# Turning the rounded hidden tile by a transposing DMA instead of TensorE, in a quantised FFN kernel

### Which function is being tuned?

```python
w = cond_weights[conditions]                       # (128, 32, 32)
y = einsum('bct,bcd->bdt', x, w)                   # x: (128, 32, 256) f32
def act_quant(x):                                  # per row of the last axis
    scale = 127 / clip(max(abs(x), axis=-1), 1e-5)
    return clip(round(x * scale), -128, 127) / scale
def weight_quant(w):
    scale = 1 / clip(mean(abs(w)), 1e-5)
    return clip(round(w * scale), -1, 1) / scale
h = gelu_tanh(act_quant(y) @ weight_quant(w1).T)   # w1: (1024, 256)
out = x + act_quant(h) @ weight_quant(w2).T        # w2: (256, 1024)
```

### What was edited?

For tiles 1 to 25 SyncE issues a transposing DMA from `g_int` into a new SBUF buffer `g_turned`, and ScalarE converts from there, three steps after the gelu instead of two. Tile 0 and tiles 26 to 31 are still turned by TensorE; GpSimd converts tile 25. TensorE's step becomes: turn and mix a pair, multiply up, multiply down. The odd sums stand in the second half of `gt_ps`, so two waits fall away. VectorE takes the maximum of a tile before the result of an older one, GpSimd computes `o_scale` a tile later, and x is loaded two tiles at a time instead of four.

```diff
+    POOL_COPY = TILES - 7
+        g_turned = sb("g_turned", [P, RING, HK // 2, P], I16)
...
-        odd_sums = yt_ps[:, 2 * D:4 * D].bitcast(F32)
+        odd_sums = gt_ps[:, H // 2:H].bitcast(F32)
+        last_odd_sums = yt_ps[:, 2 * D:4 * D].bitcast(F32)
...  # SyncE
+            def load_x_pair(pair):
+                sp.wait_ge(x_in, 16 * pair - 32)
+                load_x(2 * pair, 2).then_inc(x_in, 16)
+            def turn_tile(tile, k):
+                sp.wait_ge(g_int_ready, tile + 1)
+                if not isinstance(tile, int) or tile >= 3:
+                    sp.wait_ge(g_turned_in[k % 2], 8 * (tile - 2 + k % 2))
+                sp.dma_start(g_turned[:, k, :, :], g_int[:, k, :].bitcast(I16),
+                             transpose=True).then_inc(g_turned_in[k % 2], 16)
...
+            for quad in range(1, QUADS - 3):
+                turn_tile(QUAD * quad, 0)
+                load_x_pair(2 * quad + 6)
+                turn_tile(QUAD * quad + 1, 1)
+                store(2 * quad - 2)
+                turn_tile(QUAD * quad + 2, 2)
+                sp.wait_ge(y_ready, 2 * quad + 4)
+                load_mix(quad + 3, (quad + 1) % 2)
+                turn_tile(QUAD * quad + 3, 3)
+                store(2 * quad - 1)
+                load_x_pair(2 * quad + 7)
...  # GpSimd, in the loop, and behind it
-                    o_scale_tile(k)
+                    o_scale_tile((k - 1) % RING)
+            k = POOL_COPY % RING
+            pool.wait_ge(g_turned_in[1], turned_by_dma(POOL_COPY))
+            nc.gpsimd.tensor_copy(g_t[:, k, :], g_turned[:, k, :, :].rearrange("p c n -> p (c n)").bitcast(I8)
+                                  ).then_inc(g_t_ready_pool, 1)
...  # TensorE
             def turn_pair(pair, n):
-                if not isinstance(pair, int) or pair >= 4:
-                    pe.wait_ge(result_read[1], pair - 2)
...
             def step(i, k, stage1_n=None, parity=0):
                 s = QUAD * i + k
-                down(s - 4, k, i)
                 if stage1_n is not None:
                     stage1(i + 1, parity, stage1_n)
...
-                turn(s - 2, (k - 2) % RING)
-                    up(s + 1, (k + 1) % QUAD, 2 * i + (k + 1) // 2)
+                up(s + 1, (k + 1) % QUAD, 2 * i + (k + 1) // 2)
+                down(s - 4, k, i)
...  # VectorE
             def tile_max(s, k):
                 dve.wait_ge(g_ready, s + 1)
+                if not isinstance(s, int) or s >= RING:
+                    dve.wait_ge(o_scale_done, s - RING + 1)
...
             def stage1_step(i, k, pair, n):
                 s = QUAD * i + k
-                if not isinstance(s, int) or s >= 4:
-                    result(s - 4, k)
                 copy_pair(pair - 1, 1 - n)
                 tile_max(s, k)
                 pair_max(pair, n)
                 tile_rec(s, k)
                 pair_step(pair, n)
-                if isinstance(s, int):
-                    pair_h_scale(1 - n)
                 pair_inv(pair, n)
+                result(s - 4, k)
...  # ScalarE
+            def copy_turned_by_dma(s, k):
+                act.wait_ge(g_turned_in[k % 2], 8 * (s + k % 2))
+                nc.scalar.activation(g_t[:, k, :], g_turned[:, k, :, :].rearrange("p c n -> p (c n)").bitcast(I8),
+                                     ACT.Copy).then_inc(g_t_ready, 1)
...
             def step(i, k, stage1_n=None):
                 gelu(s, k, 2 * i + k // 2)
                 if stage1_n is not None:
                     round_pair(2 * (i + 1) + stage1_n, stage1_n)
-                copy_turned(s - 2, (k - 2) % RING)
+                if isinstance(s, int):
+                    copy_turned(s - 2, (k - 2) % RING)
+                else:
+                    copy_turned_by_dma(s - 3, (k - 3) % RING)
```

More of the change, by code:

```diff
@@ L155, in adaln_ffn @@
         gt_ps_ready = sem("gt_ps_ready")
+        g_turned_in = [sem(f"g_turned_in_{name}") for name in ("even", "odd")]
+        g_t_ready_pool = sem("g_t_ready_pool")
         g_t_ready = sem("g_t_ready")
@@ L168, in halves, with turned_by_dma, sums_of, copied @@
             return ap.bitcast(F16).rearrange("p (n two) -> p n two", two=2)[:, :, 0]
+        def turned_by_dma(s):
+            return 8 * s if s % 2 == 0 else 8 * (s + 1)
+        def sums_of(s, k):
+            if k % 2:
+                return last_odd_sums if isinstance(s, int) else odd_sums
+            return o_ps
+        def copied(s):
+            return s + 1 if s < POOL_COPY else s
         def every_other(row, c, part):
             return row.rearrange("p (c n two) -> p c n two", c=HK // 2, two=2)[:, c, :, part]
-        odd_sums = yt_ps[:, 2 * D:4 * D].bitcast(F32)
+        odd_sums = gt_ps[:, H // 2:H].bitcast(F32)
+        last_odd_sums = yt_ps[:, 2 * D:4 * D].bitcast(F32)
         last_sums = [y_ps, h_ps[0][:, 0:HALF], h_ps[0][:, HALF:H], h_ps[1][:, 0:HALF]]
@@ L219, in _ @@
             sp.dma_start(mix_dram.rearrange("b c d -> b (c d)"), mix_samples[:, :]).then_inc(mix_stored, 16)
-            sp.wait_ge(x_in, 32)
-            load_x(2 * QUAD, QUAD).then_inc(x_in, 16)
+            load_x_pair(4)
             sp.wait_ge(y_ready, 2)
@@ L224, in _ @@
             load_mix(2, 0)
-            sp.wait_ge(x_in, 48)
-            load_x(3 * QUAD, QUAD).then_inc(x_in, 16)
+            load_x_pair(5)
+            turn_tile(1, 1)
             sp.wait_ge(y_ready, 4)
             load_mix(3, 1)
[L229 to L238, removed]
+            turn_tile(2, 2)
+            load_x_pair(6)
+            turn_tile(3, 3)
+            load_x_pair(7)
+            for quad in range(1, QUADS - 3):
[9 more added lines that the diff above has]
+                load_x_pair(2 * quad + 7)
+            quad = QUADS - 3
+            for k in range(QUAD):
+                turn_tile(QUAD * quad + k, k)
+                if k % 2:
+                    store(2 * quad - 2 + k // 2)
+            for k in range(2):
+                turn_tile(QUAD * (quad + 1) + k, k)
+            for pair in range(2 * quad, TILES // 2 - 2):
                 store(pair)
@@ L334, in _ @@
             pool.wait_ge(unit_ready, 2)
-            o_scale_tile(0)
             for k in range(1, QUAD):
@@ L340, in _ @@
                 round_tile(k)
-                o_scale_tile(k)
+                o_scale_tile(k - 1)
             with pool.Fori(1, QUADS - 1):
@@ L364, in _ @@
                                     ALU.mult, ALU.mult).then_inc(g_int_ready, 1)
+            o_scale_tile(QUAD - 2)
             o_scale_tile(QUAD - 1, RING)
@@ L390, in mix_pair @@
                 pair = 2 * quad + n
-                pe.wait_ge(x_in, 16 * quad + 16)
+                pe.wait_ge(x_in, 16 * pair - 16 if not isinstance(quad, int) else 16 * quad + 16)
                 if isinstance(quad, int) and pair == 1:
@@ L439, in turn @@
                     turned = gt_ps
-                    if not isinstance(s, int) or s >= 1:
-                        pe.wait_ge(g_t_ready, s)
+                    if s > TILES - QUAD - 2:
+                        pe.wait_ge(g_t_ready, copied(s - 1))
+                    elif s > 0:
+                        pe.wait_ge(result_read[1], s // 2)
                 pairs = g_int[:, k, :].bitcast(F16)
@@ L456, in down @@
             def down(s, k, i=None):
-                pe.wait_ge(g_t_ready, s + 1)
-                sums = odd_sums if k % 2 else o_ps
+                if isinstance(s, int) and s == POOL_COPY:
+                    pe.wait_ge(g_t_ready_pool, 1)
+                else:
+                    pe.wait_ge(g_t_ready, copied(s) if isinstance(s, int) else s + 1)
+                sums = sums_of(s, k)
                 if isinstance(s, int) and s >= TILES - len(last_sums):
@@ L463, in down @@
                     pe.wait_ge(result_read[k % 2], 2 * i + k // 2 - 1)
-                    if k % 2:
-                        pe.wait_ge(y_t_ready, min(2 * i + k // 2 + 2, 2 * QUADS) if isinstance(i, int)
-                                   else 2 * i + k // 2 + 2)
+                    if isinstance(s, int) and k % 2:
+                        pe.wait_ge(y_t_ready, 2 * QUADS)
                 for c in range(HK):
@@ L487, in step, with last_step @@
                 s = QUAD * i + k
-                down(s - 4, k, i)
                 if stage1_n is not None:
                     stage1(i + 1, parity, stage1_n)
-                elif isinstance(s, int) and s == TILES - QUAD:
+                up(s + 1, (k + 1) % QUAD, 2 * i + (k + 1) // 2)
+                down(s - 4, k, i)
+            def last_step(k):
+                s = TILES - QUAD + k
+                down(s - 4, k, QUADS - 1)
+                if k == 0:
                     turn_pair(2 * QUADS - 1, 1)
                 turn(s - 2, (k - 2) % RING)
-                if not isinstance(s, int) or s < TILES - 1:
-                    up(s + 1, (k + 1) % QUAD, 2 * i + (k + 1) // 2)
+                if k < QUAD - 1:
+                    up(s + 1, k + 1, 2 * (QUADS - 1) + (k + 1) // 2)
             def total(at, part):
@@ L579, in _ @@
```

(24 more changed lines are left out.)

### Where does the old version spend its time?

The page is one execution under the profiler, slowest core; times in us unless marked ns, Lnnn a source line. Parts: engine busy times, 40 slices in busy tenths (PEclk is TensorE's granted clock), DMA queues, the critical chain, the costliest instruction groups (busy, mean ns, idle before and its releaser), DMA issues.

```text
span 103.9 us, 2548 instructions
## 1 busy us (share of the span) xinstructions
PE 91.4 (88%) x681; PEld 65.2 (63%) x681; DVE 88.1 (85%) x203; ACT 84.1 (81%) x110; POOL 70.7 (68%) x136
## 2 busy tenths in 40 slices
PE   0689593997799999999999999999999999899780
PEld 0377360574567676868686767676767777666660
DVE  3377889599888999998999999989999999998850
ACT  3224677496999898989898989898989898999840
POOL 5477777947437676858585868585858585878860
PEclk9999999999999999999999999999999999999998
DMA  3988659737002631363136314530202030211025
GB/s 24 301 278 233 211 147 352 273 77 220 13 0 93 213 106 23 110 199 107 22 105 198 107 19 117 186 113 14 101 0 101 0 101 0 101 38 63 6 101 202
DMA packets 14427, 12.15 MB, mean 117 GB/s; under 512 B 4308, under 2 KB 13652, under 8 KB 14420
## 3 DMA queue, kind: packets, MB, share of 16 engines
q1 hardware_dynamic: 13568, 11.14, 34.6%
q0 software_dynamic: 400, 0.66, 2.3%
q10 hardware_dynamic: 452, 0.26, 0.8%
HBM read 7.34 MB, written 4.72 MB: 116 GB/s over the span
## 4 chain that ended last, share of the span: by engine, by line
ACT 20%; DVE 20%; DMA 16%; issue 15%; PE 14%; POOL 11%; SPq 1%; ACTq 1%; POOLq 0%; DVEq 0%
DMA x_all<-in_x 12%; ACT g L869 9%; ACT g_t L876 8%; DVE y_max L619 8%; DVE g_max L643 6%; POOL g_int L321 5%; DMA w_in<-in_w 4%; PE h_ps L426 3%; PE y_ps L403 3%; ACT y_mag L860 3%; POOL h_scale L326 2%; POOL g_inv L317 2%; PE h_ps L468 2%; PE yt_ps L468 2%; DVE y_step L624 2%
## 5 line engine op out<-in xcount | busy, mean ns | idle before, releaser
L643 DVE TENSOR_REDUCE g_max<-g 128x1 f32<-128x1024 f32 x31 | 37.6, 1213 | 1.2 <-ACT g L869 0.4
L321 POOL TENSOR_SCALAR g_int<-g,g_inv 128x1024 int8<-128x1024 f32 x31 | 34.5, 1113 | 4.2 <-POOL g_inv L317 2.3
L869 ACT ACTIVATE g<-h_ps,h_scale 128x1024 f32<-128x1024 f32 x31 | 34.7, 1119 | 1.5 <-PE h_ps L426 1.3
L426 PE MATMUL h_ps<-w_t,y_t 128*128 128x512 bf16 x124 | 31.7, 379 | 1.7 <-DVE w_t L697 1.1
L876 ACT ACTIVATE g_t<-gt_ps 128x1024 bf16<-128x1024 int8 x30 | 30.8, 1025 | 0.7
L317 POOL TENSOR_SCALAR g_inv<-g_rec 128x1 f32<-128x1 f32 x31 | 7.0, 225 | 16.2 <-DVE g_rec L652 14.8
L403 PE MATMUL y_ps<-x_all,mix 128*128 (+1 forms) x60 | 16.5, 397 | 0.9 <-DMA x_all<-in_x 0.9
L426 PEld LDWEIGHTS h_ps<-w_t,y_t 128*128 128x128 bf16 x124 | 10.9, 98 | 9.7 <-DVE w_t L697 1.3
L860 ACT ACTIVATE y_mag<-y_ps,y_inv 128x256 f32<-128x256 f32 x30 | 12.6, 470 | 5.4 <-DVE y_inv L629 5.4
L468 PE MATMUL o_ps<-w_t,g_t 128*128 128x256 bf16 x112 | 14.5, 273 | 0.0
L468 PE MATMUL yt_ps<-w_t,g_t 128*128 128x256 bf16 x112 | 14.5, 273 | 0.0
(11 more groups left out here) (113 smaller groups left out, 90.9 us busy)
## 6 DMA issues: line engine op xcount, KB each, us to landing
x_all<-in_x SPq DMA_DIRECT2D x7, 512.0 KB, 3.9
out<-x_all SPq DMA_DIRECT2D x14, 256.0 KB, 2.2
w_in<-in_w SPq DMA_DIRECT2D x2, 512.0 KB, 4.6
w_in<-in_w SPq DMA_DIRECT2D x4, 256.0 KB, 3.3
x_all<-in_x SPq DMA_DIRECT2D x2, 256.0 KB, 3.7
mix_dram<-mix_samples SPq DMA_DIRECT2D x1, 512.0 KB, 3.4
mix<-mix_dram SPq DMA_DIRECT2D x24, 16.0 KB, 1.8
out<-x_all SPq DMA_DIRECT2D x2, 128.0 KB, 1.9
```

What stands on the lines that cost most here:

```text
L321: nc.gpsimd.tensor_scalar(g_int[:, k, :], g[:, k, :], g_inv[:, k:k + 1], 1.0, ALU.mult, ALU.mult).then_inc(g_int_ready, 1)
L426: ins = nc.tensor.matmul(h_ps[k % 2][:, n * HALF:(n + 1) * HALF], y_t[:, k // 2, (k % 2) * D + c * P:(k % 2) * D + (c + 1) * P], w1_t[:, c ...
L643: nc.vector.tensor_reduce(g_max[:, k:k + 1], g[:, k, :], AX.X, ALU.max, apply_absolute_value=True).then_inc(g_max_done, 1)
L869: nc.scalar.activation(g[:, k, :], h_ps[k % 2][:, :], ACT.Gelu_apprx_tanh, scale=h_scale[:, k:k + 1]).then_inc(g_ready, 1)
```

### What were the times without the change?

| | |
|---|---|
| time, median of 3 runs | 105.73 us (105.44 to 106.84) |
| time of the profiled execution | 105.63 us |
| its span, first to last instruction | 103.9 us |
| busy: TensorE (PE), VectorE (DVE), ScalarE (ACT), GpSimd (POOL) | 91.4, 88.1, 84.1, 70.7 us |
| transposes of g_int on TensorE, 120, mean of one | 11.6 us, 219 ns |
| copies of the turned g on ScalarE, 30, mean of one | 30.8 us, 1025 ns |
| rounding of g on GpSimd, 31, mean of one | 34.5 us, 1113 ns |
| mean granted clock of TensorE | 0.997 of full |

### Did it help?

Run time went up by 4.2%.

The changed kernel takes 110.09 us (110.03 to 110.72) where the kernel before took 105.84 us beside it: a ratio of 1.0417, with a 95% interval of 1.0373 to 1.0460. It is slower by 4.2%. The profiled execution took 110.03 us, and its span is 108.3 us where it was 103.9 us. The ratios leave out executions more than 1.5% above the fastest of their kernel, and the medians keep them.

The account below looks back on a forecast made before the run. The prediction took a ring through ScalarE and VectorE, 5.04 us for two tiles, to bound the loop. Its sum was 105.7 - 1.1 (loop) + 1.2 (copy from SBUF) + 0.3 (tail) = 106.1 us, between 103.6 and 111.

Parts of the forecast that it names:

- the ring: In the tile loop, y_mag, copy, gelu, maximum, y_inv and the next y_mag close the loop, 5.04 us for two tiles.
- a gain of several microseconds: Way to faster: TensorE was the true limit and the ring tightens; 3.7 us won, 102 us; faster by over 2%: 0.14.
- The ring kept its links: In the loop every link stays: gelu, maximum, y_inv, y_mag, one copy; at most 12 pairs x 0.09 = 1.1 us won.
- VectorE's new order wins little: In the loop, VectorE's own work fills the ring almost wholly, so moving results behind the maxima wins little.
- The copy from SBUF: ScalarE's copy in the loop now reads SBUF: up to 0.1 us more in each pair, 1.2 us lost.
- The tail: Behind the loop, a GpSimd copy is added, estimated at 0.3 us.
- the way to slower: SyncE's one queue needs 3.0 us per turned tile, not 2.56; 11 us over 25 tiles, 117 us; slower by over 2%: 0.32.
- the likelier verdict: For the whole kernel's time, a change within 2%, given a chance of 0.54.

### Why was the prediction right in its main reading and wrong in its sum?

The main cause: in the loop the change frees an engine that does not set the pace, and it pays in four other places: a new wait of VectorE inside the ring that sets the pace, a conversion on GpSimd that comes late in the tail, a stretch at the start of the loop with TensorE's clock at half, and turned tiles that SyncE's queue delivers late. With three of the four transposes of every tile in the loop taken out of the kernel before, its time is 105.80 us, a ratio of 1.0005 (0.9977 to 1.0033). The changed kernel was also timed with four repairs at once: eight places for the maxima, so that the new wait goes; tile 25 converted by ScalarE; matmuls of zeros in TensorE's idle gap; and one load of x issued earlier. Its time falls from 110.09 to 106.34 us, from a ratio of 1.0417 to 1.0068. So about 3.5 of the 4.2% go with these four repairs, and in the loop the transposes' time pays nothing back.

- **TensorE's relief is worth nothing in the loop.** The prediction said that the loop is closed by a ring through ScalarE and VectorE (y_mag, copy, gelu, maximum, y_inv, y_mag again; 5.04 us for two tiles), in which no transpose of g stands, although TensorE is busy all the time. This was right, and it is what kept the forecast from a gain of several microseconds. In a stretch where TensorE was busy 12.00 of 12 us, its transposes of g were not on the path: without three of four, two tiles took 5.11 us, as before. The tiles turned ahead of the loop were not tested in this way.
- **The ring kept its links: right, but it did not keep its length.** The prediction let the loop win up to 1.1 us, because the pace, 5.13 us for two tiles, was 0.09 us above the ring. It lost instead: the changed kernel takes 5.20 us. The step that failed is this term. The 5.04 us was the shortest of the turns (5.04, 5.12, 5.05, 5.30 us in order), and the one excess that went was that of each fourth, 0.17 us or about 0.04 us a turn. It came from a result in front of a maximum, where VectorE waited 0.46 us for `o_scale`, and the change puts the maximum first. So the prediction's view that VectorE's new order wins little holds, with 0.34 us in the whole loop. What outweighed it is a wait that the prediction overlooked. A new wait of VectorE for `o_scale` stands ahead of each maximum, and costs 0.08 us once in each turn of the ring though its event is long past; the slower copy accounts for the other 0.04 us of the 0.12 us by which a turn grew. With more places for the maxima and no such wait, turns fell from 5.16 and 5.24 us to 5.08 and 5.15, and the kernel took 109.41 us.
- **The copy from SBUF: right in kind, too large.** The prediction put up to 0.1 us a pair on it, from a copy with other types. It measured 1058 ns where the copy from PSUM took 1025 ns, and 0.05 us more from the copy's start to gelu's.
- **The tail: right in kind, mis-sized.** A GpSimd conversion was put at 0.3 us. The stretch behind the gelu of tile 28 grew by 1.77 us. The conversion of tile 25 came behind GpSimd's rounding of tile 27, ended at 95.07 us, and held a product in TensorE's queue in front of the transposes that ScalarE waited for. With ScalarE converting it, that stretch shrank by 0.90 us. In the kernel with all four repairs it is still 0.76 us longer than before, and its stretch up to the gelu of tile 6 is 0.79 us shorter. The two belong together by a count of the copies on ScalarE: a copy comes three steps behind its gelu and no longer two, so three instead of four stand ahead of the gelu of tile 6, and seven instead of six behind that of tile 28. This is worked out from the traces, and no run tried the lag by itself.
- **The head was not in the sum.** Ahead of the turning of a pair at 27.2 us the kernel before had transposes of tile 1 and a product on TensorE, and an idle gap of 0.61 us. Without them the gap is 1.73 us, and the granted clock is 0.50, 1.2 GHz, from 28 to 30 us. With matmuls of zeros in that gap the clock stayed at full, a gelu came 1.45 us sooner, and the kernel took 108.87 us. The Trainium skill, "TensorE: Matmul & The Clock Gate", section "What's actually happening", says that the throttled clock is the default and that activity releases it; these two runs agree. But the idle gap makes the halving likely and not certain: with zeros in the gap none of 12 executions had a mean clock as low as 0.98, without them 10 of 16 had, yet in the kernel in which only tile 25's conversion had moved the gap stood at 1.73 us as well and the clock stayed at 1.00 in all four.
- **SyncE's queue: named, with the wrong price.** The prediction had it as the way to slower, at 3.0 us for a tile and 117 us. The queue does deliver a tile in each 2.6 to 2.7 us, but barely: between the stores at 54.39 and 65.14 us, some 10.7 us or four tiles, its issues add up to 0.58 + 0.47 + 4 x 1.2 + 0.37 + 0.58 + 2.01 = 8.8 us, and a wait for an earlier load comes on top. Two copies came late, by 0.83 and 0.24 us; the first stretched its turn of the ring from 5.24 to 6.17 us, the second stretched none. With one load of x in each four tiles issued earlier, one copy was late, by 0.28 us, and the kernel took 109.46 us, though the intervals of the two kernels overlap. When zeros kept TensorE's clock at full, six copies were late by 2.8 us: a quicker start ran sooner into this queue, and of the 1.45 us that it had gained 0.7 us were left at the last gelu.

The predicted 106.1 us was 4 us too low, within a range up to 111 us, and the likelier verdict, no change beyond 2%, did not come. That the time fell within the range is partly luck: the way to slower that was named, 11 us in SyncE's queue, lengthened one turn of the ring by 0.93 us, and the new wait, the clock at the start and most of the tail's growth were in no term. The four single repairs do not simply add up, since each shifts when the others strike. How much each contributes is therefore known only roughly; that nearly all of the loss goes when all four are made is shown.

### What carries over to other kernels?

A fully busy engine may still be off the path: look for the ring of waits that closes in the measured pace, and test it by dropping a part of the busy engine's work. Read the length of the ring over several turns, since its shortest turn is no bound for the mean. When work is taken from an engine, read what the new order does to the ring itself (each added wait just behind the event that everybody waits for counts fully, though it is satisfied), to the idle gaps of TensorE near the start, and to the in-order queues of the engines that take the work over. A converter moved to an engine with much idle time can still be late, if its place in that engine's order comes behind something slower.

### What did the runs show of the hardware?

- A transposing DMA of a 128 KB tile holds SyncE's queue for 1.19 to 1.20 us as a rule (1188/1195/1727 ns), while a store of 256 KB holds it for 0.58 us; they land 2.5 and 2.4 us after issue. The Trainium skill, "Advanced Engine Details and Errata", section "X-Bar Transpose (TRN2)", says that transposing DMAs are as fast as regular ones. The landing times agree roughly: a store of 128 KB landed 2.2 us after issue. The time in the issuing queue does not, and here that was the scarce part.
- A wait whose event came long ago cost VectorE about 0.08 us (0.12 instead of 0.04 us from gelu's end to the maximum; 0.08 us a turn of the ring came back when it was taken out).
- TensorE's granted clock was 0.50 from about 27 to 30 us, after an idle gap of 1.73 us, in the changed kernel, and stayed at 1.00 after the same gap in another kernel.
